# Four graph layers: the last group's tail in feature halves, the third group's last norm on VectorE, no z sigmoid, negated score minima

## The edit

Group 3's input part of n (`ni`), its tanh, blend, transposes and statistics are made for one half of the features at a time, each in PSUM banks of its own; its store is one DMA per graph. Group 2 joins `FAST`: its last norm runs on VectorE from PSUM, without ScalarE's copy of the rows, ScalarE's scaling and GpSimd's affine. GpSimd no longer turns tanh into the sigmoid of z; VectorE uses t = tanh directly, so that the new state is twice as large, and the last norm adds 4 eps in place of eps. In every softmax VectorE takes the minimum of the negated, scaled scores, which is the shift itself, in place of a maximum that a second operation scales; the exponential reads the negated scores. Orders of all engines change in places, the order of the loads too. `z:3` goes to bank 0 and no longer waits for the r tanh, and `ni` of group 3 no longer waits for `gated_nh`.

```diff
-FAST = [3]
+FAST, LAST = [2, 3], 3
...
-        "load_x:0 load_cols:0 load_w:0 load_adj:0 load_rows:0 load_w:1 load_x:1 load_adj:1 load_x:2 load_w:2 load_w:3 "
-        "load_w:4 load_w:5 load_rows:1 load_w:6 load_w:7 load_w:8 load_w:9 load_adjT:0 load_w:10 load_w:11 load_w:14 "
-        "load_w:12 load_w:13 store:0 store:1 store:2 store:3 ",
+        "load_x:0 load_cols:0 load_w:0 load_adj:0 load_adj:1 load_rows:0 load_x:1 load_w:1 load_x:2 load_w:2 load_w:3 "
+        "load_w:4 load_w:6 load_w:7 load_w:5 load_rows:1 load_w:8 load_w:9 load_w:10 load_adjT:0 load_w:11 load_w:12 "
+        "load_w:13 load_w:14 store:0 store:1 store:2 store:3 ",
...
+        def gate_bank(g):
+
+            return bank[0] if g.group == LAST else bank_pair(g)[1]
+
+        def ni_half(m):
+            return bank[2 + m][:, 0:TOK]
+
+        def new_half(m):
+            return bank[1 + 6 * m][:, 0:TOK].rearrange("p (b t) -> p b t", b=PAIR)
...
+                if g.group == LAST:
+                    for b in range(PAIR):
+                        sp.wait_ge(lab["last_done"], PAIR * FAST.index(g.group) + b + 1)
+                        sp.dma_start(out_g[g.group][:, b, :], X[:, g.group, b, :]).then_inc(lab["stored"], 16)
+                    return
                 if g.group in FAST:
-                    sp.wait_ge(lab["last_done"], FAST.index(g.group) + 1)
+                    sp.wait_ge(lab["last_done"], PAIR * (FAST.index(g.group) + 1))
                 else:
                     sp.wait_ge(lab["result_done"], g.now)
                 sp.dma_start(out_g[g.group], X[:, g.group, :, :]).then_inc(lab["stored"], 16)
...
-                    peak, shift, total, share = (t[:, g.group, b, :] for t in soft_e)
+                    shift, total, share = (t[:, g.group, b, :] for t in soft_e)
+
                     for h in range(HEADS):
                         last = dve.tensor_tensor_reduce(prob[:, b, h, :], score_of(b, h), edge_bias_b[:, g.group, b, :],
-                                                        1.0, LOWEST, ALU.add, ALU.max, peak[:, h:h + 1])
-                    last.then_inc(dve_step, 1)
-                    dve.wait_ge(dve_step, own.next())
-                    dve.tensor_scalar(shift, peak, -att_scale, None, ALU.mult).then_inc(ev["shift"], 1)
+                                                        -att_scale, HIGHEST, ALU.add, ALU.min, shift[:, h:h + 1])
+                    last.then_inc(ev["shift"], 1)
...
+            def n_before_tanh_last(m):
+                def piece(g):
+                    dve.wait_ge(lab["ni_psum"], g.now + m)
+                    if m == 0:
+                        dve.wait_ge(lab["hn_done"], g.now)
+                    new = new_of[g.group % 2][:, m, :]
+                    dve.tensor_tensor(new, ni_half(m), new, ALU.add).then_inc(lab["pre_done"], 1)
+                return piece
+
+            def blend_last(m):
+                def piece(g):
+                    h, n, t, new = (s[g.group % 2][:, m, :] for s in (hT_full_of, rn_of, z_of, new_of))
+                    dve.wait_ge(lab["n_done"], g.now + m)
+                    dve.scalar_tensor_tensor(out=new, in0=t, scalar=1.0, in1=n, op0=ALU.subtract, op1=ALU.mult).then_inc(dve_step, 1)
+                    dve.wait_ge(dve_step, own.next())
+                    dve.tensor_tensor(new, h, new, ALU.subtract).then_inc(lab["newT_done"], 1)
+                return piece
+
             def kept(g):
 
-                h, rest = hT_full_of[g.group % 2][:, :, :], z_of[g.group % 2][:, :, :]
-                dve.wait_ge(lab["z_done"], g.now)
-                dve.scalar_tensor_tensor(out=h, in0=rest, scalar=1.0, in1=h, op0=ALU.subtract, op1=ALU.mult).then_inc(dve_step, 1)
+                h, t = hT_full_of[g.group % 2][:, :, :], z_of[g.group % 2][:, :, :]
+                dve.wait_ge(lab["z_tanh"], g.now)
+                dve.scalar_tensor_tensor(out=h, in0=t, scalar=1.0, in1=h, op0=ALU.add, op1=ALU.mult).then_inc(dve_step, 1)
                 kept_step[g.group] = own.next()
 
             def blend(g):
-                h, n, rest, new = (t[g.group % 2][:, :, :] for t in (hT_full_of, rn_of, z_of, new_of))
+                h, n, t, new = (s[g.group % 2][:, :, :] for s in (hT_full_of, rn_of, z_of, new_of))
                 dve.wait_ge(lab["n_done"], g.now)
-                dve.tensor_tensor(new, rest, n, ALU.mult).then_inc(dve_step, 1)
+                dve.scalar_tensor_tensor(out=new, in0=t, scalar=1.0, in1=n, op0=ALU.subtract, op1=ALU.mult).then_inc(dve_step, 1)
                 dve.wait_ge(dve_step, own.next())
-                dve.tensor_tensor(new, new, h, ALU.subtract).then_inc(lab["newT_done"], 1)
+                dve.tensor_tensor(new, h, new, ALU.subtract).then_inc(lab["newT_done"], 1)
+
+            def stats_last(m):
+                def piece(g):
+                    dve.wait_ge(lab["new_psum"], g.now + m)
+                    for b in range(PAIR):
+                        last = dve.bn_stats(stats_of[g.group][:, b, 6 * m:6 * m + 6], new_half(m)[:, b, :])
+                    if m == 0:
+                        return
+                    last.then_inc(dve_step, 1)
+                    dve.wait_ge(dve_step, own.next())
+                    mv = norms["_3"][MV][:, g.group]
+                    for b in range(PAIR):
+                        last = dve.bn_aggr(mv[:, b, :], stats_of[g.group][:, b, :])
+                    last.then_inc(lab["mv3"], 1)
+                    dve.wait_ge(lab["mv3"], g.now)
+                    for b in range(PAIR):
+                        for c in range(C):
+                            own_part = slice(c * P, (c + 1) * P)
+                            last = dve.scalar_tensor_tensor(out=X[:, g.group, b, own_part], in0=new_half(c)[:, b, :], scalar=mv[:, b, 0:1],
+                                                            in1=rows[:, ROW["norm_g3"], own_part], op0=ALU.subtract, op1=ALU.mult)
+                    last.then_inc(dve_step, 1)
+                    kept_step["result", g.group] = own.next()
+                return piece
 
...
                 for b in range(PAIR):
-                    last = dve.scalar_tensor_tensor(out=X[:, g.group, b, :], in0=X[:, g.group, b, :], scalar=rstd[:, b:b + 1],
-                                                    in1=rows[:, ROW["norm_b3"], :], op0=ALU.mult, op1=ALU.add)
-                last.then_inc(lab["last_done"], 1)
+                    dve.scalar_tensor_tensor(out=X[:, g.group, b, :], in0=X[:, g.group, b, :], scalar=rstd[:, b:b + 1],
+                                             in1=rows[:, ROW["norm_b3"], :], op0=ALU.mult, op1=ALU.add).then_inc(lab["last_done"], 1)
...
             def z(g):
-                pe.wait_ge(lab["r_tanh"], g.now)
-                gate_part(bank_pair(g)[1], 3, hT_of[g.group % 2], True, False)
-                gate_part(bank_pair(g)[1], 2, oT_of[g.group % 2], False, True).then_inc(lab["z_psum"], 1)
+                if g.group == LAST:
+                    pe.wait_ge(lab["new_rows"], 2)
+                else:
+                    pe.wait_ge(lab["r_tanh"], g.now)
+                gate_part(gate_bank(g), 3, hT_of[g.group % 2], True, False)
+                gate_part(gate_bank(g), 2, oT_of[g.group % 2], False, True).then_inc(lab["z_psum"], 1)
 
             def ni(g):
                 pe.wait_ge(lab["hn_done"], g.now)
                 gate_part(bank_pair(g)[0], 4, oT_of[g.group % 2], True, True).then_inc(lab["ni_psum"], 1)
+
+            def ni_last(m):
+                def piece(g):
+                    split_product(ni_half(m), [wg(4, c, m) for c in range(C)], [[t[:, c, :] for t in oT_of[g.group % 2]] for c in range(C)]).then_inc(lab["ni_psum"], 1)
+                return piece
+
+            def new_turned_last(m):
+                def piece(g):
+                    pe.wait_ge(lab["newT_done"], g.now + m)
+                    for b in range(PAIR):
+                        last = pe.transpose(new_half(m)[:, b, :], new_of[g.group % 2][:, m, b * P:(b + 1) * P], ident[:, :])
+                    last.then_inc(lab["new_psum"], 1)
+                return piece
 ...
-        "mean0:3 oT_lo:2 mean1:3 mean2:3 mean3:3 stats_3:1 gated_nh:2 oT_lo:3 n_before_tanh:2 kept:2 blend:2 "
-        "gated_nh:3 stats_3:2 n_before_tanh:3 kept:3 blend:3 stats_3:3 result:3 ",
+        "oT_lo:2 mean0:3 stats_3:1 mean1:3 mean2:3 mean3:3 gated_nh:2 oT_lo:3 n_before_tanh:2 kept:2 blend:2 stats_3:2 "
+        "gated_nh:3 result:2 n_before_tanh_a:3 kept:3 n_before_tanh_b:3 blend_a:3 blend_b:3 stats_3a:3 stats_3b:3 "
+        "result:3 ",
```

More of the change, by code:

```diff
@@ L37 @@
 MASKED = -1e30
-LOWEST = -3.0e38
+HIGHEST = 3.0e38
 LN_EPS = 1e-5
 COUNT_EPS = 1e-8
+TWICE = 2.0
 COLS = {"bq": C, "bk": C, "b1": FC, "ln1_g": C, "ln1_b": C, "ln2_g": C, "ln2_b": C, "qk_b0": 2, "qk_b1": 2,
@@ L262, in wg @@
             return part(GATE + which // 2, (which % 2) * 512 + c * D + m * P)
-        soft_e = [sb(n + "_e", [P, groups, PAIR, HEADS]) for n in ("peak", "shift", "total", "share")]
```

(63 more changed lines are left out.)

## The program it belongs to

```python
# L0: x = x + attention(ln(x)) @ wo + bo;  x = x + gelu(ln(x) @ w1 + b1) @ w2 + b2   (8 heads, mask and edge bias)
# L1, twice, and L2: masked attention of one head over x, then x = ln(x + ctx)
# L3, a gated unit over the labels of adj:
agg = jnp.einsum('dbmn,bnh->bmdh', weight, hid)          # mean of the neighbours of each of 4 labels
out = relu(linear(agg, Wd, bd))
r = sigmoid(linear(out, Wri, bri) + linear(hid, Wrh, brh))
z = sigmoid(linear(out, Wzi, bzi) + linear(hid, Wzh, bzh))
n = tanh(linear(out, Wni, bni) + r * linear(hid, Wnh, bnh))
out = (1.0 - z) * n + z * hid
return (out - mu) / sqrt(var + 1e-5) * gamma + beta      # over the 256 features
```

## Baseline

| | |
|---|---|
| time, median of 3 runs | 277.33 us (277.13 to 277.46) |
| profiled execution, span of the slowest core | 259.9 us |
| span of the other cores | 257.6 to 259.2 us |
| PE busy | 240.9 us, 93% |
| DVE busy | 196.5 us, 76% |
| ACT busy | 155.3 us, 60% |
| POOL busy | 138.6 us, 53% |

### Its profile

How to read it: one execution, slowest core, us unless ns; L and a number is a source line. 1 busy time by engine, 2 the same in 40 slices (tenths; PEclk the granted TensorE clock), 3 DMA queues, 4 the chain that set the end, 5 groups by cost and what they waited for, 6 DMA issues and landing times.

```text
span 259.9 us, 5321 instructions; the slowest of 8 cores (257.6 to 259.9 us)
## 1 busy us (share of the span) xinstructions
PE 240.9 (93%) x1960; PEld 226.5 (87%) x1960; DVE 196.5 (76%) x568; ACT 155.3 (60%) x410; POOL 138.6 (53%) x168
## 2 busy tenths in 40 slices
PE   7979788899999999999999999999999999999950
PEld 7868667799999899999999899899999998899940
DVE  2157996999889897896796598878978478894744
ACT  1357878895339978768946556664453447343540
POOL 2231977452238473780645999869682580206464
PEclk9999979999999999999999999999999999999995
DMA  5888940000230000200001500000000000000112
GB/s 95 218 220 274 309 167 0 3 0 4 54 112 1 3 0 11 74 3 0 0 4 42 203 0 1 3 0 0 3 0 3 0 1 3 0 1 3 40 40 81
DMA packets 6873, 12.81 MB, mean 49 GB/s; under 512 B 576, under 2 KB 4672, under 8 KB 6720
## 3 DMA queue, kind: packets, MB, share of 16 engines
q1 hardware_dynamic: 6848, 12.48, 16.1%
HBM read 11.43 MB, written 1.05 MB: 48 GB/s over the span
## 4 chain that ended last, share of the span: by engine, by line
PE 68%; ACT 8%; DVE 8%; POOL 6%; DMA 5%; issue 2%; SPq 1%; POOLq 0%; DVEq 0%; ACTq 0%
PE bank L1113 16%; PE bank L1115 15%; PE bank L1114 15%; PE bank L1107 14%; PE bank L1102 4%; ACT prob L645 4%; DMA adj_in<-in_adj 2%; DMA X<-in_x 2%; POOL prob L515 1%; PE bank L1232 1%; DVE hid_lo L806 1%; POOL maskT L559 1%; DVE prob L896 1%; PE bank L1220 1%; ACT L645 1%
## 5 line engine op out<-in xcount | busy, mean ns | idle before, releaser
L515 POOL TENSOR_TENSOR prob<-prob,share_e 128x1024 f32<-128x1024 f32 x8 | 16.7, 2082 | 23.1 <-DVE share_e L907 23.1
L645 ACT ACTIVATE prob<-prob,shift_e 128x128 f32<-128x128 f32 x64 | 24.8, 393 | 0.3 <-DVE shift_e L900 0.2
L790 DVE BATCH_NORM_STATS2 stats<-X 128x6 f32<-128x256 f32 x46 | 17.3, 418 | 9.2 <-DMA X<-in_x 4.8
L488 POOL TENSOR_SCALAR neg<-mv 128x2 f32<-128x2 f32 x15 | 4.0, 264 | 36.2 <-DVE mv L794 35.8
L714 ACT ACTIVATE X<-X,offset,rstd 128x256 f32<-128x256 f32 x30 | 16.3, 594 | 9.5 <-POOL offset L495 9.5
L667 ACT ACTIVATE hid_lo_full<-bank,cols 128x256 f32<-128x256 f32 x32 | 13.4, 470 | 14.1 <-PE bank L1115 13.9
L1113 PE MATMUL bank<-xT_hi,w_lo 128*128 128x256 f32 x64 | 19.4, 302 | 0.1
L524 POOL TENSOR_TENSOR X<-X,rows 128x512 f32<-128x512 f32 x11 | 15.3, 1392 | 6.6 <-PE bank L1102 4.2
L1113 PE MATMUL bank<-n2T_hi,w_lo 128*128 128x256 f32 x64 | 18.7, 292 | 0.0
L1113 PE MATMUL bank<-w_hi,hid_lo 128*128 128x256 f32 x64 | 18.6, 290 | 0.0
L1115 PE MATMUL bank<-xT_hi,w_hi 128*128 128x256 f32 x64 | 18.4, 288 | 0.0
(11 more groups left out here) (176 smaller groups left out, 934.1 us busy)
## 6 DMA issues: line engine op xcount, KB each, us to landing
w_lo_full<-in_w SPq DMA_DIRECT2D x11, 512.0 KB, 5.6
first_raw<-in_w SPq DMA_DIRECT2D x2, 512.0 KB, 5.9
w_hi_full<-in_w SPq DMA_DIRECT2D x2, 512.0 KB, 6.9
rows<-in_rows SPq DMA_DIRECT2D x1, 1024.0 KB, 8.0
out_rows<-X SPq DMA_DIRECT2D x4, 256.0 KB, 2.2
X<-in_x SPq DMA_DIRECT2D x2, 256.0 KB, 4.4
X<-in_x SPq DMA_DIRECT2D x1, 512.0 KB, 6.2
adj_in<-in_adjT SPq DMA_DIRECT2D x1, 512.0 KB, 5.5
```

The costliest lines, as they stand in the source:

```text
L515: pool.tensor_tensor(p_, p_, share.unsqueeze(2).broadcast_to([P, HEADS, P]), ALU.mult).then_inc(ev["prob"], 1)
L645: last = act.activation(p_, p_, ACT.Exp, bias=shift[:, h:h + 1], scale=att_scale, accum_out=total[:, h:h + 1])
L790: last = dve.bn_stats(stats[:, b, :], X[:, g.group, b, :] if source is None else source[:, b, :])
```

## On the chip

The kernel needs nearly the same time, 0.4% less.

With the change the kernel took 276.28 us (median of 9 runs, 275.83 to 276.74), before 277.33 us (277.02 to 277.53). The ratio is 0.996, with a 95% interval of 0.9946 to 0.9973: 1.05 us less, where 2.2 us less was forecast. The direction was right and the size was just under half.

A forecast was written before the change was run, and what follows sets the result against it. TensorE was taken as the bound through the last group's gates, with a serial tail of about 10 us behind. Terms 0.7 + 1.2 + 0.1 + 0.2 = 2.2 us off 277.33 gave 275.1 us, range 273.9 to 276.3 us.

The forecast's parts named there:

- the loads: Start of the kernel: the reordered loads were counted as zero, within half a us.
- the danger: Start: second mask load delays the first by 3 us or more, everything shifts, about 278.2 us; chance of slower 0.03.
- The tail: Serial work of about 10 us on other engines behind TensorE's last product, where the change was to act mostly.
- the reciprocal root: Last group's norm: GpSimd, freed of the third group's affine, starts the root at once; about 0.7 us less.
- the halves: Last group: addition and tanh start under the second half's product, and later steps to statistics overlap; 1.2 us less.
- the store: End of kernel: last store half as large, first starts one half-result, 0.44 us, sooner; 0.1 us less.
- The z sigmoid: Gates: the z sigmoid that GpSimd loses was claimed to lie off the path; no gain was given for it.
- The saved shift operations: Every softmax: maxima of negated scores drop a 0.25 us shift operation each; counted as 0.2 us in all.
- The forecast's own example of such an operation: Softmax: the 0.25 us shift operation that the forecast cited from the profile before.

## Afterwards

### Why the prediction was half right

**The main cause: the new order of loads took back 2.6 us of a gain of 3.9 us.** The changed kernel with the old order of loads took 273.68 us, beside 277.57 us for the kernel before in the same series of runs; the change as it is took 276.28 us, beside 277.33 us. The kernel before with the new order took 279.15 us, 1.6 us more than without it. The prediction counted the loads as zero, "within half a us". That step failed.

- It did name the danger, masks of the later groups running beside the first mask and pushing back X, but put 3 us or more on it and treated it as a rare way to a slower kernel. What happens is milder and certain. X of group 1 is issued about half a microsecond later, because what it waits for lands later, and it is longer under way: 6.5 us in place of 5.6 us on one core. The mean over it is ready at 15.7 us on average, before at 14.3 us. TensorE has too little other work at that point: its longest wait for the normalised rows is 1.2 to 2.3 us on the cores at the lower clock, with the old loads at most 0.8 us. On those cores the statistics behind the first attention of group 0 are complete at 46.9 us on average, with the old loads at 44.7 us.
- It overlooked the second part of the reordering. GpSimd splits weight chunk 4 ahead of a softmax product, that split waits for chunks 4 and 5 together, and chunk 5 is now loaded behind 6 and 7. With the early loads alone in their old order, GpSimd stood 2.3 us for it on the slowest core, and TensorE's longest wait for the product was 5.5 us there, with all loads in the old order 2.7 us. This shows on cores at the full clock. At the lower clock, at which the slowest core of every timed run of the change ran, the same wait is 2.2 us with either order.

**The tail: right, and somewhat too small.** Forecast were 2.0 us: 0.7 for the reciprocal root that GpSimd can start at once, 1.2 for the halves, 0.1 for the store. From the end of group 2's transposes to the end the traces show 14.4 to 14.7 us before and 12.2 to 12.4 us after, of which 0.1 us is the faster matmuls. On the four cores before whose last transposes ran at the full clock, the forecast's terms measure:

- the halves 1.3 us: from the last product's end to the complete statistics it is 4.9 us before and 3.6 us after;
- the root 0.5 us: from there to the start of the result it is 1.8 us before and 1.3 us after. With the last group whole again the root gains 0.7 us, as forecast; in halves VectorE makes the scaling in four operations (1.13 us) in place of two (0.88 us) and ends behind the root;
- the store 0.4 us: from the last result to the end it is 2.65 us on average before and 2.23 us after. This term was too small by 0.3 us.

On the other four cores TensorE's clock had fallen to half in the last transposes. There the halves bring 1.75 us, since hardly any core after falls to it, and the root 0.1 us. The sum is 2.2 us on both kinds.

With the last group whole again the kernel took 277.74 us, 1.2 to 1.5 us more than the change.

**The z sigmoid: probably right that it is off the path.** No run puts it back. In the last gate before, GpSimd makes it from 249.62 to 250.24 us while VectorE adds until 250.28, and VectorE goes on without a wait.

**The saved shift operations: forecast 0.2 us, not measured.** With the maxima back, the stretch from about 42 us to the end takes 213.8 to 214.0 us, 1.5 us more. But that moves the large tiles too, and the matmuls start 118.5 to 119.0 ns apart. An estimate from the mean distances and their counts gives the matmuls 1.2 us of it. The same estimate gives 1.6 us for the unused tile, which cost 1.4 us, so it cannot tell 0.2 us for the operations from nothing. The forecast's own example of such an operation lies at 33 us, ahead of that stretch.

**What was not in the sum at all: 1.5 us from addresses.** Removing the tiles of the maxima moved every large tile by 320 bytes. Matmuls with n2T, hT or oT (inputs of the products, turned) as an operand start every 116.7 ns in place of every 120.0 ns. An unused tile of 320 bytes that puts the old addresses back costs 1.4 us of the stretch from about 42 us to the end, 213.9 us in place of 212.5 us on the same chip, at the full clock. At the lower clock the early products do not gain; the same stretch fell from 230.3 us (229.1 to 231.2, the kernel before with the new loads) to 226.7 us, 3.6 us in place of 3.9 us, and the cores there lie too far apart to say how much of it the addresses are.

**The account, by the timed runs.** With the old loads and the old addresses the changed kernel took 2.35 us less than the kernel before (259.46 and 261.81 us, cores at the full clock; interval 1.6 to 2.8 us), which is the tail. With the old loads alone it took 3.9 us less (on another chip, slowest cores at the lower clock). The new loads gave 2.6 us back, 2.8 us against each series' own kernel before, and 1.05 us remained. That the time still came out near the forecast is luck: a cost counted at nothing, the loads, and a gain counted at nothing, the addresses, stood against each other.

### What to carry to other kernels

When a change touches the order of loads at the start of a kernel that is bound further on, take each load with the piece that waits for it, in the fixed lists of all engines: a load two places later stalls what stands behind its user, too, and so does one that shares a semaphore with an earlier load. A removed tile moves all that lie behind it; compare the mean time of an untouched matmul group before and after, and put the addresses back with an unused tile before crediting the operations. And read a wait on all cores, not only on the slowest, before it is counted in full.

### What the runs showed of the hardware that was not expected

- The same 128x256 matmul started every 116.7 ns or every 120.0 ns with its tiles 320 bytes apart, at the full clock. With the tiles 32 bytes above the old place, as with the maxima put back, it was 118.5 to 119.0 ns on average. Which bits of the address decide was not tried.
- Between executions, and between cores of one die in one execution, the mean granted clock was 0.98 or 0.88, and a core's span with the change 254 to 258 us or 271 to 275 us. On one chip all but one of 46 timed executions had cores at 0.88 (277.57 us for the kernel before), on the other 10 of 29 (261.81 us). The cores at 0.88 had a granted clock of about 0.81 from about 15 us to about 174 us, lower in places up to 45 us, and the upper level behind it, while TensorE was busy without a break around 174 us.
- The last transposes, four matmuls behind an idle stretch of TensorE of about 3 us, took 0.75 us from blend to statistics when they ran at the upper level and 1.21 us when the clock had fallen to the half. Both came about equally often (four cores each in the kernel before). In halves TensorE stood 1.5 us, and six of eight cores ran both pairs of transposes at the upper level (0.44 us each).
